# Cutting the routing, the combination and the split of the expert units into pieces, and issuing the oldest pair first in the mixture-of-experts iterations

**Trace summary.** One profiled execution on the slowest core, in us unless ns is written; L12 is line 12 of the kernel. 1 busy time (PEld: TensorE's weight loads), 2 busy tenths in 40 slices (PEclk: granted clock), 3 DMA queues, 4 the chain that ended last, 5 costly groups with the idle time before them and its releaser, 6 DMA issues.

```text
span 836.6 us, 13991 instructions
## 1 busy us (share of the span) xinstructions
PE 739.3 (88%) x5093; PEld 584.9 (70%) x5093; DVE 565.3 (68%) x1168; ACT 386.0 (46%) x738; POOL 336.1 (40%) x297
## 2 busy tenths in 40 slices
PE   4789999999998998998999799877888779898996
PEld 2577762888783597884488677367887668686885
DVE  7666983485797557798557988175555568776745
ACT  4254148444227644425744412863466445353553
POOL 6253135253133344233425476320230466462333
PEclk9999998998998999999999999998899979999999
DMA  5902001001000100200100421105354511110000
GB/s 185 332 7 74 1 3 56 1 1 43 30 1 19 39 1 1 72 2 3 56 1 1 152 89 65 39 1 170 104 188 152 170 52 39 45 38 26 1 26 25
DMA packets 32194, 48.34 MB, mean 58 GB/s; under 512 B 3648, under 2 KB 26752, under 8 KB 31872
## 3 DMA queue, kind: packets, MB, share of 16 engines
q1 hardware_dynamic: 28048, 38.18, 14.0%
q0 software_dynamic: 3072, 8.39, 3.2%
q10 hardware_dynamic: 1008, 0.88, 0.3%
HBM read 27.32 MB, written 19.92 MB: 56 GB/s over the span
## 4 chain that ended last, share of the span: by engine, by line
PE 62%; DVE 22%; issue 6%; ACT 5%; POOL 2%; DMA 1%; SPq 0%; DVEq 0%; POOLq 0%; ACTq 0%
PE PS L541 36%; PE PS L1895 5%; PE PS L1862 4%; PE PS L1883 3%; PE PS L2024 2%; PE PS L1860 2%; PE PS L2001 2%; DVE acc L646 2%; PE PS L1847 2%; DVE acc L1099 1%; DVE hl L1756 1%; DVE ht L1752 1%; DVE st L1108 1%; ACT union L1425 1%; DVE turned L1639 1%
## 5 line engine op out<-in xcount | busy, mean ns | idle before, releaser
L637 POOL TENSOR_TENSOR hid_l<-hid_t,hid_h 128x512 fp32r<-128x512 f32 x64 | 86.7, 1355 | 206.7 <-ACT hid_h L627 206.6
L541 PE MATMUL PS<-xTh,Wh 128*128 128x512 f32 x256 | 112.7, 440 | 2.4 <-ACT hid_t L621 1.7
L1677 DVE TENSOR_REDUCE mx<-PS 128x1 f32<-128x384 f32 (+3 forms) x176 | 102.6, 634 | 7.5 <-PE PS L1862 6.8
L627 ACT ACTIVATE hid_h<-hid_t 128x512 fp32r<-128x512 f32 x64 | 40.3, 630 | 136.1 <-DVE hid_t L632 136.1
L541 PE MATMUL PS<-xTh,Wl 128*128 128x512 f32 x256 | 102.3, 400 | 0.0
L541 PE MATMUL PS<-xTl,Wh 128*128 128x512 f32 x256 | 102.0, 399 | 0.0
L621 ACT ACTIVATE hid_t<-PS 128x512 f32<-128x512 f32 x64 | 38.1, 595 | 95.5 <-PE PS L541 92.5
L541 PE MATMUL PS<-Wh,hid_h 128*128 128x256 f32 x256 | 77.1, 301 | 1.5 <-POOL hid_l L637 1.5
L1425 ACT ACTIVATE union<-PS 128x512 f32<-128x512 f32 (+1 forms) x144 | 67.1, 574 | 18.2 <-PE PS L1883 17.8
L632 DVE TENSOR_TENSOR hid_t<-hid_t,PS 128x512 f32<-128x512 f32 x64 | 43.8, 685 | 44.5 <-PE PS L541 44.2
L541 PE MATMUL PS<-Wl,hid_h 128*128 128x256 f32 x256 | 73.0, 285 | 0.0
(11 more groups left out here) (317 smaller groups left out, 1994.3 us busy)
## 6 DMA issues: line engine op xcount, KB each, us to landing
wraw<-w_ffn_dram SPq DMA_DIRECT2D x8, 768.0 KB, 5.1
wraw<-x_sort SPq DMA_DIRECT2D x24, 256.0 KB, 2.9
y_sort<-oTs SPq DMA_DIRECT2D x24, 256.0 KB, 2.1
x_sort<-oTs SPq DMA_DIRECT2D x1, 4096.0 KB, 15.7
unit_raw<-w_moe_dram SPq DMA_DIRECT2D x1, 3072.0 KB, 11.8
acc<-x_dram SPq DMA_DIRECT2D x4, 512.0 KB, 7.2
x_sort<-oTs SPq DMA_DIRECT2D x1, 2048.0 KB, 21.5
out_dram<-yout SPq DMA_DIRECT2D x4, 512.0 KB, 2.9
```

The costliest lines, as they stand in the source:

```text
L541: ins = eng.matmul(psum, lhs, rhs, start=first and n == 0, stop=last and n == 3 * len(pairs) - 1)
L627: eng.activation(hid_h[n % 2][m][:, :], hid_t[h % 2][:, :], ACT.Copy).then_inc(XS["hi_done"], 1)
L637: eng.tensor_tensor(hid_l[n % 2][m][:, :], hid_t[h % 2][:, :], hid_h[n % 2][m][:, :].bitcast(F32), ALU.subtract).then_inc(XS["lo_done"], 1)
L1677: emptied(dve.tensor_reduce(mx[:, t, h:h + len(heads)], bank[:, 0:len(heads) * w].rearrange("p (j q) -> p j q", q=w), AX.X, ALU.max), RING ...
```

**Starting point.**

| what | value |
|---|---|
| time, median of 3 runs | 836.01 us (832.97 to 836.46) |
| profiled execution, its time | 838.3 us |
| its span | 836.6 us |
| TensorE busy | 739.3 us (88%) |
| VectorE busy | 565.3 us (68%) |
| ScalarE busy | 386.0 us (46%) |
| GpSimd busy | 336.1 us (40%) |
| mean granted TensorE clock | 0.96 |
| chain that ended last, shares | TensorE 62%, VectorE 22%, issue 6%, ScalarE 5%, GpSimd 2%, DMA 1% |

**Computes.**

```python
x = L0_attn_x                                  # 4 batches of 512 tokens, 256 wide, f32
xn = layernorm(x)
x = x + L0_attn(xn) + L0_ffn(xn)
xn = layernorm(x)
x = x + L1_attn(xn) + L1_ffn(xn)

def L0_attn(x):                                # 16 heads, 4 KV heads of 16, causal
    ...
    x = x + ao @ w_o
    hm = rmsnorm(x) * moe_norm_w
    scores = softmax(hm @ gate_w)              # 8 experts
    top_scores, top_idx = top_k(scores, 2)
    top_scores = top_scores / sum(top_scores)
    g = silu(einsum('td,edi->tei', hm, w1))
    u = einsum('td,edi->tei', hm, w3)
    out = einsum('tei,eid->ted', g * u, w2)    # inner width 128
    return x + sum(out[tok, top_idx] * top_scores[..., None], axis=1)

def L0_ffn(x):                                 # 7 gated experts, the best 3, and a shared one, width 256
    return ffn(x, Ws1, Wsg, Ws2) + sum(w_e * ffn(x, W1[e], Wg[e], W2[e]) for e in range(7))

def L1_attn(x):                                # linear attention, 8 heads of 32
    ...
def L1_ffn(x):                                 # ternary weights, 256 -> 1024 -> 256
    h = square(relu(x @ w1.T))
    return (h * rsqrt(mean(h * h) + eps)) @ w2.T
```

**Patch.** In `moe_stage` an iteration is D, H, U, T (oldest pair first) in place of T, U, H, D on every engine, and the first two T move ahead of the last two expert slots of the first layer. The registers with an expert's place are loaded behind an earlier U or D (`pe_expert`). The choice of experts, and the ranking with the placing, are three pieces each, and the weights of the last batch are computed in the second layer's first two batches. Of the eight units, five are split on VectorE alone (copy and subtraction) between the steps of the last batch's second attention pass, three as before. The combination goes tile by tile: that of the first batch in iterations 21 to 24, that of the others between the steps of `LAYER2`, whose statistics, normalising and turning come later.

```diff
...
-UNITS_POOL = ()
+UNITS_LATE = (1, 2, 7)
...
-LAYER2 = ([("stats", 0)]
-          + [("kv", 0), ("kv", 1), ("kv", 2), ("h", 0), ("kv", 3), ("hi", 0), ("h", 1), ("lo", 0), ("q", 0), ("norm", 0)]
-          + [("hi", 1), ("h", 2), ("lo", 1), ("y", 0), ("q", 1), ("hi", 2), ("vk", 0), ("h", 3), ("lo", 2), ("y", 1)]
-          + [("tx", 0), ("hi", 3), ("o1", 0), ("o1", 1), ("h", 4), ("lo", 3), ("tl", 0), ("y", 2), ("o1", 2), ("o1", 3)]
-          + [("tx", 1)]
-          + [("hi", 4), ("h", 5), ("lo", 4), ("y", 3), ("ot", 0), ("ot", 1), ("hi", 5), ("h", 6), ("lo", 5), ("tl", 1), ("y", 4)]
+LAYER2 = ([("kv", 0), ("bias", 0), ("cmb", 0), ("kv", 1), ("kv", 2), ("cmb", 1), ("h", 0), ("kv", 3), ("hi", 0), ("h", 1), ("lo", 0)]
+          + [("q", 0), ("cmb", 2), ("hi", 1), ("h", 2), ("lo", 1), ("y", 0), ("cmb", 3), ("q", 1), ("hi", 2), ("vk", 0)]
+          + [("h", 3), ("lo", 2), ("stats", 0), ("y", 1), ("hi", 3), ("o1", 0), ("o1", 1), ("h", 4), ("lo", 3), ("norm", 0)]
+          + [("y", 2), ("o1", 2), ("o1", 3), ("tx", 0), ("hi", 4), ("h", 5), ("lo", 4), ("tl", 0), ("y", 3), ("ot", 0), ("ot", 1)]
+          + [("tx", 1), ("hi", 5), ("h", 6), ("lo", 5), ("tl", 1), ("y", 4)]
...
-PLACES = dict(w2=32, start=1, qkv=1, rope=4, split0=6, split1=3, qt=(2, 5, 7), p1=(1, 3, 6, 9),
-              p0=0, negm=2, nt=2, av=1, ot=1, ao=2, wo=1)
-SENT_AT = {2 + (i * 18) // 10: i for i in range(TOP * NT * EARLY)}
+PLACES = dict(w2=32, start=1, qkv=1, rope=4, split0=6, split1=4, qt=(2, 5, 7), p1=(1, 3, 6, 9),
+              p0=0, negm=2, nt=3, av=1, ot=1, ao=2, wo=1)
+POS_AT = {1: 0, 3: 1, 5: 2}
+SENT_AT = {4 + (i * 17) // 10: i for i in range(TOP * NT * EARLY)}
 FIRST_AT = {8: "c1", 18: "c2", 22: "c3"}
 TERN_AT = {0: ("tern", 0), 2: ("tern", 1), 4: ("tern", 2), 14: ("tern", 3), 18: ("tern", 4), 25: ("tern", 5)}
-WEIGH_AT = {7: ("sel", 0), 30: ("wt", 0), 32: ("wt", 1), 36: ("wt", 2)}
+SEL_AT = {6: ("sel", 0), 8: ("sel", 1), 10: ("sel", 2)}
+UNIT_AT = {3: ("us", 0), 14: ("us", 3), 25: ("us", 4), 35: ("us", 5), 39: ("us", 6)}
+WEIGH_AT = { 30: ("wt", 0), 32: ("wt", 1), 36: ("wt", 2)}
...
-        if i == 1:
-            body.append(("early", 0))
-        if i == 4:
-            body.append(("rk", 0))
-        if i == 6:
-            body.append(("pos", 0))
+        if i in (1, 3, 5):
+            body.append(("early", (i - 1) // 2))
...
-    experts(PLACES["p0"])
+    body.append(("rk", 0))
...
+        if n in POS_AT:
+            body.append(("pos", POS_AT[n]))
...
-        body += [table[n] for table in (TERN_AT, WEIGH_AT) if n in table]
+        body += [table[n] for table in (TERN_AT, SEL_AT, UNIT_AT, WEIGH_AT) if n in table]
     experts(PLACES["av"])
     body += [("av", s) for s in range(HQ - AV_LAG, HQ)]
-    body += [("mw", e) for e in range(3)]
+    body += [("mw", e) for e in UNITS_LATE]
     experts(PLACES["ot"])
     for t in range(NT):
         body.append(("ot", t))
-    body += [("ml", e) for e in (0, 1)]
-    body += [("mw", e) for e in range(3, 6)]
-    experts(1)
-    body += [("mw", e) for e in range(6, NE)]
-    body += [("ml", e) for e in (2, 3, 4)]
-    experts(PLACES["ao"] - 1)
+    body += [("ml", e) for e in UNITS_LATE[:1]]
+    experts(PLACES["ao"])
     body += [("ao", k) for k in range(DK)]
-    body += [("ml", e) for e in (5, 6)]
+    body += [("ml", e) for e in UNITS_LATE[1:2]]
     experts(PLACES["wo"])
-    body.append(("ml", 7))
     body += [("wo", t) for t in range(NT // 2)]
+    body += [("ml", e) for e in UNITS_LATE[2:]]
+    experts(SLOTS - slot[0] - 2)
+    body += [("T", n) for n in range(2)]
...
-ROUTE_AT = {2: [("mt", 0)], 3: [("mt", 1)], 4: [("lg", 0)], 5: [("rt", 0), ("sel", 0)], 7: [("rk", 0)], 8: [("pos", 1)],
-            **{9 + i: [("sc", 2 * i), ("sc", 2 * i + 1)] for i in range(NT)},
-            14: [("wt", 0)], 15: [("wt", 1)], 16: [("wt", 2)]}
+ROUTE_AT = {1: [("mt", 0)], 2: [("mt", 1)], 3: [("lg", 0)], 4: [("rt", 0), ("sel", 0)], 5: [("sel", 1)], 6: [("sel", 2)],
+            7: [("rk", 0)], 8: [("pos", 0)], 9: [("pos", 1)], 10: [("sc", 0), ("sc", 1), ("pos", 2)],
+            **{10 + i: [("sc", 2 * i), ("sc", 2 * i + 1)] for i in range(1, NT)}}
 def moe_stage():
     stage = []
     for i in range(PAIRS + 3):
-        stage += [(name, i - n) for n, name in enumerate(("T", "U", "H", "D")) if 0 <= i - n < PAIRS]
+        stage += [(name, i - n) for n, name in ((3, "D"), (2, "H"), (1, "U"), (0, "T"))
+                  if 0 <= i - n < PAIRS and (name, i - n) not in (("T", 0), ("T", 1))]
         stage += ROUTE_AT.get(i, [])
         if 4 <= i < 4 + B:
             stage.append(("wq", i - 4))
-        if 10 <= i < 14:
-            stage.append(("tt", i - 10))
-        stage += {24: [("cmb", 0)], 25: [("stats", 0), ("norm", 0)], 26: [("tx", 0), ("tx", 1)]}.get(i, [])
+        stage += {19: [("tt", 0)], 20: [("tt", 1)], 24: [("tt", 2)], 25: [("tt", 3)]}.get(i, [])
+        if PAIRS - 3 <= i <= PAIRS:
+            stage.append(("cmb", i - PAIRS + 3))
+        stage += {24: [("stats", 0)], 25: [("norm", 0)], 26: [("tx", 0), ("tx", 1)]}.get(i, [])
     return stage
 MOE = moe_stage()
+WEIGH_LATE = {(0, "y", 5): 0, (0, "sum", 0): 1, (1, "y", 5): 2}
...
-        def dve_choose(eng, b, link):
+        def dve_choose(eng, b, part, link):
             tiles, wide = token_tiles(b), [P, NT, NE, NE]
...
             mine = glog[:, tiles, :].rearrange("p t (i o) -> p t i o", o=1).to_broadcast(wide)
             other = glog[:, tiles, :].rearrange("p t (o j) -> p t o j", o=1).to_broadcast(wide)
             lower = tri_s[:, :, :].rearrange("p (o i) j -> p o i j", o=1).to_broadcast(wide)
-            eng.tensor_tensor(c0, other, mine, ALU.is_gt)
-            link(eng.tensor_tensor(c1, other, mine, ALU.is_equal))
-            link(eng.tensor_tensor(c1, c1, lower, ALU.mult))
-            link(eng.tensor_tensor(c0, c0, c1, ALU.add))
-            link(eng.tensor_reduce(gsc[:, tiles, :], c0, AX.X, ALU.add))
-            link(eng.tensor_scalar(mask_b[:, tiles, :], gsc[:, tiles, :], TOP - 0.5, None, ALU.is_lt))
             at = NT * b + int(b >= EARLY)
-            for t in range(NT):
-                link(eng.tensor_tensor(before[:, at + t + 1, :], before[:, at + t, :], mask_b[:, NT * b + t, :],
-                                       ALU.add))
-            eng.sem_inc(picked, 1)
+            if part == 0:
+                eng.tensor_tensor(c0, other, mine, ALU.is_gt)
+                link(eng.tensor_tensor(c1, other, mine, ALU.is_equal))
+                link(eng.tensor_tensor(c1, c1, lower, ALU.mult))
+            elif part == 1:
+                link(eng.tensor_tensor(c0, c0, c1, ALU.add))
+                link(eng.tensor_reduce(gsc[:, tiles, :], c0, AX.X, ALU.add))
+                link(eng.tensor_scalar(mask_b[:, tiles, :], gsc[:, tiles, :], TOP - 0.5, None, ALU.is_lt))
+            elif part == 2:
+                for t in range(NT):
+                    link(eng.tensor_tensor(before[:, at + t + 1, :], before[:, at + t, :], mask_b[:, NT * b + t, :],
+                                           ALU.add))
+                eng.sem_inc(picked, 1)
...
+        def pe_expert(eng, n, j):
+
+
+            if n >= PAIRS or 2 * n + j in expert_at:
+                return
+            eng.wait_ge(blk_ready, 1 + int(n >= PAIRS_EARLY))
+            expert_at[2 * n + j] = eng.value_load(blk_i[0:1, 2 * n + j:2 * n + j + 1], min_val=0,
+                                                  max_val=(NE - 1) * UNIT)
...
+                if n < 3:
+                    for j in range(2):
+                        pe_expert(eng, n, j)
             elif name == "U":
                 if n == 0:
-                    eng.wait_ge(unit_lo["dve"], NE - len(UNITS_POOL))
-                    eng.wait_ge(unit_lo["pool"], len(UNITS_POOL))
-                    eng.wait_ge(blk_ready, 1)
+                    eng.wait_ge(unit_lo, NE)
                     eng.wait_ge(XS["silu"], HALVES * B + 1)
                 elif n == 1:
                     eng.wait_ge(XS["t_done"], HALVES * B + 1)
-                elif n == PAIRS_EARLY:
-                    eng.wait_ge(blk_ready, 2)
                 eng.wait_ge(xt_done, n + 1)
                 if n >= 2:
                     eng.wait_ge(gu_done, n - 1)
                 for j in range(2):
-                    c = 2 * n + j
-                    at = expert_at[c] = eng.value_load(blk_i[0:1, c:c + 1], min_val=0, max_val=(NE - 1) * UNIT)
-                    high, low = (v[q].rearrange("p (k c) -> p k c", k=DK) for v in (xh, xl))
+                    at = expert_at[2 * n + j]
+                    high, low = (v.rearrange("p (k c) -> p k c", k=DK) for v in (xh_at(n)[:, :], xl[q]))
                     tok = slice(j * P, j * P + P)
                     ins = three(eng, GU_BANKS[q][:, j * D:(j + 1) * D],
                                 [(high[:, k, tok], low[:, k, tok], unit_h[:, bass.ds(at + k * 2 * HM, 2 * HM)],
                                   unit_l[:, bass.ds(at + k * 2 * HM, 2 * HM)]) for k in range(DK)])
```

(143 more changed lines are left out.)

**After the run.** Change in run time: +2.5%.

The changed kernel takes 856.79 us (median of four runs, 851.92 to 859.49) against 836.24 us beside it: a ratio of 1.0246 with a 95% interval of 1.0192 to 1.03. It is 20.6 us slower. The profiled execution took 851.92 us, with a span of 850.1 us.

A forecast was written before the change was run, and what follows sets the result against it. TensorE, 88% busy, was taken to bound the kernel nearly everywhere; savings of 4, 3.5, 7, 4.5 and 3.5 us sum to 22.5, taken as 19 for returning waits, giving 817 us, range 806 to 828.

The forecast's parts named there:

- its way to a slower time: Mixture and second layer: uncovered split before every U, plus later normalising delaying each batch, 841 us in all; slower's chance 0.06.
- the strongest way to the other side: Mixture: with T last, every U could wait about 0.8 us for the turned pair's split, 19 us over 24 pairs.
- all waits that might return: Whole sum: some of the 22.5 us gained returns as other waits, so 19 us was taken.
- Splits of the mixture's weights (units) gone early and early turns: Before the mixture: 4 us off the 4.4 us attention-output wait, 3.5 us off the first pair's 3.7 us wait.
- The 3.7 us wait in it: First pair's turn: wait for its high half, behind the last batch's normalising; early turns should save 3.5 us.
- Choice and placing in pieces, weighing moved away: Expert routing: three waits of 9.3 us stand behind choice, placing and weighing in one piece each; some 7 us saved.
- The first batch's combination: Before the second layer: 4.12 us ahead of normalising, spread over earlier iterations, with part of a 3.2 us wait; 4.5 us saved.
- The second layer's waits: Second layer: nine waits for hidden activations' low half, 10.8 us, of which a third, 3.5 us, should go.

**Why the prediction was wrong.**

The forecast was 817 us, 19 us faster. The change made the kernel 20.6 us slower, 856.8 us against 836.2.

**The main cause is the second layer's new order.** The change moved the statistics of the next batch from the start of a batch, and the normalising from its first quarter, into its middle, where VectorE has no room: there it also copies the attention's state, divides four outputs and splits hidden activations, and in the first batch it ran from 693.6 to 705.5 us without a gap. TensorE then waited 4.8, 4.7 and 3.4 us for the normalised rows in three batches; some 1.4 us of each of the first two is one VectorE subtraction that GpSimd lengthened. With the old order of this layer alone put back, these waits vanished and the time fell by 12.9 us, to 843.9 us. With only the turns of the normalised rows moved later the time stayed at 856.5 us, and most of the waits returned at the hidden activations and the turned rows; with only the combination in one run again it stayed at 853.9 us, with the same 12.9 us of waits. So neither the distance of the turn nor the combination's pieces is the cause by itself; what is left is the two steps' place on a full engine, by elimination, since they were not moved alone. The prediction saw it: its way to a slower time, 841 us in all, had the later normalising delay each batch. But its sum put that at nothing and took a gain of 3.5 us from this layer. That is the step that failed most: the layer's new order cost 12.9 us.

**The second cause is the oldest pair first.** In the mixture T turns a pair's rows, U and D are its upper and lower products and H turns its activations. With T last in an iteration, the split of the turned rows (0.61 us on ScalarE, 0.70 us on VectorE) and U, which needs it, form a closed chain, T, copy, subtraction, U, T, of 3.75 us; with T first the pair took 3.42 us. With T first alone put back the time fell by 10.0 us, to 846.8 us. The prediction named this uncovered split as the strongest way to the other side, at 19 us, twice what it cost, and then gave it no share in its sum, which kept 3.5 us for all waits that might return. That is the other step that failed, and the rows for it were there. The copy and the subtraction stand between T and U whatever the order; it is only a question of what TensorE does meanwhile, and with T last that is D and H, 0.94 us (0.72 and 0.22) against 1.3 us of split without its waits.

**The terms of the sum, one by one.**

- Splits of the mixture's weights (units) gone early and early turns, 7.5 us forecast. From the attention output's turn to the first U it came nearly as said: 11.4 us in place of 18.5. But the attention pass before it, where the five splits went, grew by 7.6 us with that turn. The prediction said that VectorE has room there. It has on average (6.8 us busy in the 22.0 of the pass before); but it takes its steps in order, and a split between two copies of the attention sums held one of them back until TensorE had waited 3.3 us. Both stretches together took 50.9 us before and 51.4 with the change; with all units back behind the pass 50.3, and 48.6 with the other two parts put back as well. The term is worth nothing. The 3.7 us wait in it, put down to a high half, was for the first pair's low half: the buffer's name (wo_h) misled, and the sum is not touched by it.
- Choice and placing in pieces, weighing moved away, 7 us forecast. The waits fell as said, but not the time, because the new order made a wait of each pair. With the old order of the pairs the mixture from first U to last D took 91.5 us in place of the 95.9 before, and 93.4 with all three parts put back, so the term was 2.5 to 4.4 us.
- The first batch's combination, 4.5 us forecast. From last D to the second layer's first hidden product the changed kernel took 11.5 us, 12.2 before; with the old order of the pairs 8.2 us. The term measured 4.0 us there, near the forecast, and the new order of the pairs ate most of it.
- The second layer's waits, 3.5 us forecast. The waits for hidden activations fell by 2.6 us, but 12.9 us of waits for the normalised rows came; the layer grew by 13.4 us.

**What was right** is that the pieces free TensorE. With the second layer's order, the order of the pairs and the place of the units put back together, and all else of the change kept, the kernel took 831.0 us, a ratio of 0.9926 (0.9897 to 0.9956) to the kernel before. The three costs add roughly: 12.9, 10.0 and 3.4 us singly, the last not clear of noise, and 25.8 us together.

What stays open: why the second layer is 4.1 us longer in that last kernel than before (157.9 against 153.8 us). Its products account for 2.8 us of it, 136.2 us at a mean granted clock of 0.95 against 133.4 at 0.97, and idle time for 1.3; the weights of the last batch, which the change computes there, were not run alone. And open is what lowers the clock in the attention pass: with the units back behind it, it still took 25.1 us against 22.0 before, with TensorE busy 1.9 us longer at a granted clock of 0.93 in place of 1.00.

**What to carry to other kernels.**

When work is cut into pieces and spread, look at each new place for the next thing on that engine that somebody waits for, not at the busy share of the stretch: an engine that takes its steps in order can pass on what is put ahead of that step as a wait, here 3.3 us at one copy. A long run of work at a seam between batches can be the cheap place for it, if the other engine has work there that needs none of it. And before reversing the order in a software pipeline, add up the closed chain of the step whose cover is taken away; if it is longer than the pair's own work, it becomes the period (3.75 against 3.42 us here). When moving the waiter later only changes the names of the waits, look to the engine waited for, not to the distance.

**What the runs showed of the hardware.**

A wait of TensorE cost more than its own length. The second layer, before and after (the windows' columns are those above):

```profile
682.78:836.60 153.81, 133.38 (x823) 116.75 (x821) 103.14 (x245) 73.80 (x146) 71.94 (x55) 0.97 0.09 28
```

```profile
682.91:850.10 167.19, 138.27 (x823) 121.33 (x821) 109.06 (x266) 75.87 (x148) 69.43 (x53) 0.93 0.08 25
```

Of the 13.4 us, 8.5 are idle time of TensorE (28.9 us against 20.4); in the other 4.9 the same 823 products took longer, at a mean granted clock of 0.93 in place of 0.97. Around the wait of 4.8 us it can be followed: TensorE stood still from 699.3 to 704.1 us; the granted clock, a microsecond at a time, was 1.00 up to 702, 0.50 (1.2 GHz) from 703 to 709 us and 1.00 again from 710; a hidden product that took 0.39 us before the wait took 0.63 behind it.

VectorE and GpSimd lengthened one another. GpSimd's mask of 0.64 us took 1.35 us beside a unit's subtraction, which took 1.27 us where it takes 0.95 with no GpSimd instruction beside it. A subtraction of the hidden activations took 2.15 us in place of 0.68, and ended 0.57 us after a GpSimd addition; the first row is VectorE's timeline after, the second GpSimd's:

```profile
700.56 2.15 DVE L1794 TENSOR_TENSOR hl<-ht,hh 128x512 fp32r<-128x512 f32 x1
```

```profile
700.87 1.27 POOL L1612 TENSOR_TENSOR h2sum<-h2sum,h 128x512 f32<-128x512 f32 x1
```

Of the 32 such subtractions in the changed kernel, the eleven with no GpSimd instruction beside them took 0.67 to 0.69 us. Two took 2.15 us, and both stand right ahead of the normalising, in the batches where TensorE waited 4.8 and 4.7 us; in the third batch the same one took 0.84 us and TensorE waited 3.4. So about 1.4 us of each longer wait is this lengthening and not VectorE's own work. The kernel before has three such long ones too (2.12 to 2.20 us): what is new is the place. It goes the other way as well. At 805.42 us a subtraction began 0.03 us before the addition and kept its 0.68 us, and the addition took 1.80 us in place of 1.27:

```profile
805.42 0.68 DVE L1794 TENSOR_TENSOR hl<-ht,hh 128x512 fp32r<-128x512 f32 x1
```

```profile
805.45 1.80 POOL L1612 TENSOR_TENSOR h2sum<-h2sum,h 128x512 f32<-128x512 f32 x1 [1.17 <-ACT h L1506]
```

The Trainium skill, "SBUF — State Buffer", section "Who interferes with whom", says that a VectorE instruction with two inputs in SBUF contends with a GpSimd instruction that reads SBUF, and that issue order decides who blocks. The trace agrees with the contention, with 2.15 us in place of 0.68. On the order it agrees at 805.42 us; at 700.56 us VectorE's record begins 0.31 us before the addition's, and VectorE still ended last, so the recorded starts alone do not tell who blocks.
